# Cross attention: SyncE instead of ACT issues the four DMAs that carry a batch's row sums to the denominators' tile

## The diff under test

ACT no longer issues the four DMAs, nor waits for its own read-out and for the stored inverses ahead of them. SyncE issues them from batch b+1's first turn, behind the loads of that turn (q, k and v for six groups ahead) and a wait for the fourth read-out, and before the loads of the second turn. For the last batch SyncE issues them behind its loop.

```diff
-        act_seen = st.sem("act_seen")
...
+                def spread_sums(b, s):
+
+                    sp.wait_ge(out_read, 1 + GROUPS * (b + 1))
+                    for h in range(GROUP):
+                        row = ROW_TILE * h + HD
+                        sp.dma_start(den[ROW_TILE * h:ROW_TILE * (h + 1)],
+                                     total[s][row:row + 1].rearrange("p g (j c) -> p (g j) c", c=GROUPS * D // ROW_TILE)).then_inc(sums_loaded, 16)
+
...
                             load(b + ahead_b, ahead_g, (GROUPS * s + g + LOADED) % SLOTS)
                         if first:
                             continue
+                        if g == 0:
+                            spread_sums(b - 1, 1 - s)
                         if g == 1:
                             spread_inverses(b - 1)
...
                 by_batch(sp, batch, 2)
+                spread_sums(B - 1, 1)
                 spread_inverses(B - 1)
...
                     nc.scalar.activation(total[s][:, g], out_ps[:], ACT.Copy).then_inc(out_read, 1)
-                    if g == GROUPS - 1:
-
-                        act.wait_ge(out_read, 1 + GROUPS * (b + 1))
-                        act.wait_ge(inv_stored, 16 * b)
-                        act.sem_inc(act_seen, 1)
-                        for h in range(GROUP):
-                            row = ROW_TILE * h + HD
-                            act.dma_start(den[ROW_TILE * h:ROW_TILE * (h + 1)],
-                                          total[s][row:row + 1].rearrange("p g (j c) -> p (g j) c", c=GROUPS * D // ROW_TILE)).then_inc(sums_loaded, 16)
```

## The program it belongs to

```python
q = q.reshape(b, HEADS, HEAD_DIM, t)
k = k.reshape(b, HEADS, HEAD_DIM, s)
v = v.reshape(b, HEADS, HEAD_DIM, s)
dot = jnp.einsum('bhdt,bhds->bhts', q, k) / math.sqrt(HEAD_DIM)
mask = target_mask[:, :, :, None] * source_mask[:, :, None, :]
dot = mask * dot - (1.0 - mask) * NEG
amap = jax.nn.softmax(dot, axis=-1) * mask
out = jnp.einsum('bhts,bhds->bhdt', amap, v)
```

## Baseline

| what | value |
|---|---|
| time, median of three runs | 2095.41 us (2094.09 to 2095.43) |
| the profiled execution's own time | 2090.97 us |
| its span | 2089.1 us |
| busy over the span | PE 85%, DVE 47%, ACT 31%, POOL 25% |
| DVE row maxima, L957 | 512 x 683 ns = 318.3 us busy |
| ACT exponentials, L1025 | 256 x 1020 ns = 251.0 us busy |
| four DMA issues on ACT, L1010 | 32, of 513 / 612 / 1009 ns (min / median / max) |
| PE idle before L883 for ACT's L1017, from 390 to 727 us | 11.4 us in 7 waits, longest 2.1 |
| granted TensorE clock from 436 to 544 us | 1.00 |

### One profiled run, no edit

One profiled execution on the slowest core, in us unless ns is written; L12 is line 12 of the kernel. 1 busy time (PEld: TensorE's weight loads), 2 busy tenths in 40 slices (PEclk: granted clock), 3 DMA queues, 4 the chain that ended last, 5 costly groups with the idle time before them and its releaser, 6 DMA issues. The chain is left out here.

```text
span 2089.1 us, 38329 instructions
## 1 busy us (share of the span) xinstructions
PE 1779.1 (85%) x13228; PEld 1105.8 (53%) x13228; DVE 973.4 (47%) x1901; ACT 650.8 (31%) x1181; POOL 513.5 (25%) x600
## 2 busy tenths in 40 slices
PE   6985839999999824999929999978976998999987
PEld 5873422222222123887827777753442457888876
DVE  4566958888888345221213544535646111111111
ACT  3661423676676610322201111102220102222211
POOL 1001343244444313333420101100012003223232
PEclk9996976999999966999969999988987999999999
DMA  3004879587775266566531000004242116485652
GB/s 124 21 30 181 289 220 167 103 131 129 120 120 81 34 194 205 108 141 139 100 65 69 15 15 15 15 17 154 87 140 78 40 52 183 108 268 125 172 132 35
DMA packets 137566, 231.12 MB, mean 111 GB/s; under 512 B 23776, under 2 KB 70040, under 8 KB 136720
## 3 DMA queue, kind: packets, MB, share of 16 engines
q1 hardware_dynamic: 92368, 151.00, 28.7%
q0 software_dynamic: 24192, 53.46, 12.7%
q10 hardware_dynamic: 20928, 25.70, 3.5%
HBM read 161.97 MB, written 67.47 MB: 110 GB/s over the span
## 5 line engine op out<-in xcount | busy, mean ns | idle before, releaser
L1855 PEld LDWEIGHTS moe_gu_ps<-moe_xsT,moe_wgu 128*128 128x128 f32 (+1 forms) x3104 | 360.7, 188 | 44.4 <-issue 42.2
L1855 PE MATMUL moe_gu_ps<-moe_xsT,moe_wgu 128*128 128x128 f32 (+1 forms) x3104 | 363.4, 277 | 3.6 <-issue 2.2
L957 DVE TENSOR_REDUCE xatt_neg_max<-xatt_s_ps 128x1 f32<-128x512 f32 x512 | 318.3, 683 | 83.4 <-PE xatt_s_ps L883 83.1
L1025 ACT ACTIVATE xatt_probs<-xatt_s_ps 128x1024 f32<-128x1024 f32 x256 | 251.0, 1020 | 106.1 <-PE xatt_s_ps L900 85.8
L883 PE MATMUL xatt_s_ps<-xatt_k,xatt_q 102*128 102x512 bf16 x512 | 186.0, 405 | 45.7 <-DMA xatt_v<-v_aug 30.3
L1863 PE MATMUL moe_y_ps<-moe_wd,moe_act_t 128*128 128x512 f32 (+1 forms) x388 | 185.4, 609 | 15.3 <-DVE moe_act_t L2036 15.3
L1914 ACT ACTIVATE moe_gate<-moe_gu_ps 128x128 f32<-128x128 f32 (+1 forms) x194 | 53.7, 277 | 400.0 <-PE moe_gu_ps L1855 399.9
L2036 DVE TENSOR_TENSOR moe_act_t<-moe_gate,moe_gu_ps 128x128 f32<-128x128 f32 (+1 forms) x194 | 54.8, 286 | 247.2 <-ACT moe_gate L1914 247.0
L2041 DVE TENSOR_SCALAR moe_y<-moe_y_ps,moe_slot_weight 128x512 f32 x77 | 57.8, 751 | 236.9 <-PE moe_y_ps L1863 131.0
L900 PE MATMUL xatt_s_ps<-xatt_q,xatt_k 105*128 105x512 bf16 x512 | 152.8, 381 | 1.0 <-ACT xatt_probs L1025 0.5
L883 PEld LDWEIGHTS xatt_s_ps<-xatt_k,xatt_q 102*128 102x128 bf16 x512 | 41.2, 98 | 208.7 <-DVE xatt_neg_max L957 115.4
(11 more groups left out here) (249 smaller groups left out, 2501.0 us busy)
## 6 DMA issues: line engine op xcount, KB each, us to landing
moe_wd<-in_moe_w_down SPq DMA_DIRECT2D x24, 512.0 KB, 7.4
moe_wgu<-in_moe_w_gate SPq DMA_DIRECT2D x16, 704.0 KB, 4.6
moe_wgu<-in_moe_w_up SPq DMA_DIRECT2D x16, 704.0 KB, 6.8
v_aug<-xproj_v_out POOLq DMA_DIRECT2D x8, 1024.0 KB, 5.9
xatt_v<-v_aug SPq DMA_DIRECT2D x32, 256.0 KB
moe_xn<-moe_ln_xn ACTq DMA_DIRECT2D x8, 1024.0 KB, 4.3
k_parts<-xproj_part ACTq DMA_DIRECT2D x16, 384.0 KB, 6.7
q_parts<-xproj_part ACTq DMA_DIRECT2D x16, 384.0 KB, 3.8
```

What stands on the lines that cost most here:

```text
L957: nc.vector.tensor_reduce(neg_max[g % 2][:, j:j + 1], s1_ps[:, bank], AX.X, ALU.max, negate=True).then_inc(max_done, 1)
L1025: nc.scalar.activation(probs[:, u % 4], s2_ps[:, u % 2], ACT.Exp).then_inc(exp_done, 1)
L1855: mm = nc.tensor.matmul(gu_ps[0:size, m, g * P:(g + 1) * P], wgu[s][:, g, c, at:at + size], xsT[:, c], start=(c == 0), stop=(c == DC - 1))
```

## Forecast, written ahead of the run

The prediction took a tight TensorE and VectorE ring to bound the stage, with ScalarE's DMA issues on its path at batch boundaries. Terms of 11.3 and 0.5 us took 2095.4 to 2083.6 us, range 2080.0 to 2088.5 us.

## On the chip

The edit saved 0.5% of the run time.

| | before | after |
|---|---|---|
| time, median of five runs each | 2095.41 us (2094.09 to 2096.97) | 2085.18 us (2083.81 to 2085.66) |
| ratio of the times | | 0.995 (95% interval 0.9935 to 0.9964) |
| span of the profiled execution | 2089.1 us | 2081.9 us |
| ACT idle before the exponentials L1025 / L1026, put down to the values' matmuls | 20.2 us in 7 waits | none |
| the sums' DMAs, median from issue to landing, 390 to 727 us / 388 to 718 us | 7.4 us | 4.4 us |

The kernel became 10.2 us faster. The profile puts the 20.2 us down to the values' matmuls, but at the earlier trace rows ScalarE spent 2.51 of the 2.88 us issuing DMAs.

The account below looks back on a forecast made before the run.

Parts of the forecast that it names:

- VectorE's gap at a batch's boundary becomes that of an ordinary group: At the stage's seven batch boundaries, VectorE's gap falls from 2.25 to 0.63 us, 1.62 us each, 11.3 us in all.
- 0.5 us at the stage's end, from quicker issues on SyncE: After the last batch, four issues and their first wait move to SyncE, at 0.3 to 0.5 us instead of 0.6 each.
- SyncE is free when the read-out ends: At a batch's boundary, SyncE issues its second turn's first load 0.16 us before ScalarE's first sums DMA, so it is free.
- The sum: Over the stage, 11.3 us from seven boundaries and about 0.5 us at the end: 11.8 us, giving 2083.6 us.
- The way to the other side: At every boundary, sums behind SyncE's loads land some 4 us too late for the reciprocal: 2112 us; chance of slower 0.03.

## Review

### Why the prediction was right

The time came out at 2085.18 us, 1.6 us above the forecast of 2083.6 us and inside its range. That it came so close is in part luck: the terms missed by 0.6, 0.4 and 1.15 us, not all in the same direction, and the runs of either kernel spread over 2 to 3 us.

**Main cause.** ScalarE issued the four DMAs in its own program order, between a batch's last read-out and the next exponential. That took 2.51 us per batch, and the exponential began 2.88 us after the read-out. With SyncE issuing them it begins after 0.34 us. Of this delay of 2.54 us some 0.9 us are slack, as VectorE's gap was 1.6 to 1.7 us wider; the rest reached VectorE's row maxima through the read-out of the maxima, which frees a PSUM bank for TensorE's next scores. TensorE's matmuls stood 11.4 us for that read-out before, and no longer do. VectorE's gaps at the seven boundaries between batches fell from 16.3 to 4.4 us in all. The number of DMAs that ScalarE issues sets the gap: with none it is 0.63 us, with two 1.1 us, with four 2.3 us, with eight 5.2 us. ScalarE's waits alone, put back without the issues, left it at 0.63 us. And the same transfers, issued by SyncE, leave it there too. So ScalarE's issuing time is the cause, and neither the waits nor the transfers.

**VectorE's gap at a batch's boundary becomes that of an ordinary group (predicted 11.3 us in all).** It did: 0.62 us, where 0.63 was expected. The seven gaps gave 11.9 us. The prediction took 1.62 us from one boundary for all seven; the first had a gap of 2.80 us and gave 2.18.

**0.5 us at the stage's end, from quicker issues on SyncE.** This term was wrong. The prediction took 0.3 to 0.5 us for an issue on SyncE, which is what SyncE's loads take. The sums' DMA takes SyncE 587 ns (median) and ScalarE 612 ns, hardly less. From the seventh reciprocal to the eighth and last the kernel needs 30.80 us before and 30.66 us after, a gain of 0.14 us: the last four issues take 2.41 us instead of 2.44, and begin 0.02 us after the read-out instead of 0.13. With two issues on each engine, at the same time, this stretch took 29.69 us: there it is sharing that saves time, and not the choice of the engine.

**SyncE is free when the read-out ends.** The prediction let SyncE issue the sums right behind the read-out at every boundary. This step failed at one of seven. SyncE began the sums 5.3 us late there, and the reciprocal waited 1.15 us. It was at the place where SyncE's loop, two batches to a turn, turns back, and SyncE stood still for 5.9 us while three packets of code arrived. With the loop written out, the standstill and the wait were gone and the stage 1.23 us shorter. In the kernel before, the same place took 0.8 us without such packets, so the trace of before couldn't show it. The Trainium skill, in "Runtime: NRT & Kernel Launch", section "Instruction fetch mechanics", says that a taken branch to a page of code outside the current window makes the engine fetch it by DMA before it goes on; by that, the trace agrees, with 5.9 us for this one. That the longer loop body is what brought the packets fits the kernels that have and lack them, but wasn't isolated: the kernel with two issues on each engine is shorter by two DMAs a batch, and differs in nothing else of SyncE's program.

**The sum.** 11.9 us of gaps, less 1.15 us, plus 0.14 us, are 10.9 us in the stage. 10.2 us were measured between the medians, and the runs of either kernel spread over 2 to 3 us.

**The way to the other side** was that the sums, behind a megabyte of loads in SyncE's queue, land 4 us too late at each boundary. They landed sooner after their issue, with a median of 4.4 us where it was 7.4 us before, and six of the seven reciprocals between batches did not wait for them. The second turn's loads, which before went out at the same moment, now come behind them; that this is why is argued from the order of issue and wasn't tested alone. The Trainium skill says in "DMA: Bandwidth & Descriptors", section "Issuing engines are not separate DMA queues", that DMAs of several issuing engines run on the same 16 DMA engines, and that a second issuing engine saves only the issuing sequencer's time. No run here tests the first half by itself. The issuing time, which the section calls usually small relative to the DMA itself, is here the source of the gain: 2.5 us per batch on an engine that others wait for, beside 7.4 us until the sums landed.

### What to carry to other kernels

Issuing a DMA is work in the issuing engine's program order (here 0.6 us each), and it isn't counted as busy: look for it in the idle time ahead of the next instruction, even where the profile names another engine as what ended that time (here TensorE, for 20.2 us that are gone with the issues), and follow who waits for that instruction. Compare the gap at such a place with the gap of an ordinary turn; the difference, times the number of places, is what moving the issues can give, and an engine's slack makes it less than the time issued. Before giving the issues to another engine, look at where that engine's loop turns back and what stands ahead of the issues in its program.

### What the runs showed of the hardware that was not expected

A standstill cost more than its length where TensorE fell to its low level behind it. With 2.88 us between the read-out and the exponential, TensorE was still busy for 2.38 of 4 us (492 to 496 us) and kept a granted clock of 1.00. With 5.59 us, in the kernel with eight issues on ScalarE, it was busy for 0.84 of 4 us and was then granted 0.58 and 0.57 over the next 8 us, and 2.8 us more were lost behind that boundary. A backward jump on SyncE took 0.8 us in three kernels and 5.9 to 6.2 us in two others, and only in the latter did packets of code arrive meanwhile.
